# Five of sixteen scan states get their input as a product with a diagonal of B, and the output stage runs in another order

### What does this kernel compute?

```python
def step(h, inp):                       # 4 directions, 256 channels, 16 states, 65,536 steps
    ut, dt, bt, ct = inp
    dA = jnp.exp(dt[..., None] * A4)
    h = dA * h + (dt * ut)[..., None] * bt[:, :, None, :]
    y = jnp.einsum('bkdn,bkn->bkd', h, ct)
    return (h, y)
...
y = out_y[:, 0] + inv_y[:, 0] + wh_y + invwh_y
y = (y - mu) * jax.lax.rsqrt(var + LN_EPS) * ln_w + ln_b
y = y * jax.nn.silu(z)
return y @ W_out.T                      # and x is added to it
```

### Which lines change?

Two of the three ways of making a scan's input are replaced. For the states marked d and p, VectorE (three states, from PSUM) or GpSimd (two states, from SBUF) lays B on the diagonals of four 128x128 squares, and TensorE multiplies the transposed dt·u with them, which gives the input in PSUM without a transpose. The spread of B over the partitions is gone, and so is VectorE's product with it. Eleven states stay with ScalarE. Two pairs of ScalarE's instructions are joined into one each. In the output stage the shift of the layer norm comes before the gate on VectorE, and the copy of the result out of PSUM moves from ScalarE to VectorE.

```diff
-    WAYS = "SVSSSGSSSGVSSSSS"
+    WAYS = "SSSdSSdSdSSSSpSp"
     by_scalar = [n for n in range(NS) if WAYS[n] == "S"]
-    by_pool = [n for n in range(NS) if WAYS[n] == "G"]
-    by_vector = [n for n in range(NS) if WAYS[n] == "V"]
-    turned_ways = [n for n in range(NS) if WAYS[n] != "V"]
-    PER_S, PER_G, PER_V, PER_T = len(by_scalar), len(by_pool), len(by_vector), len(turned_ways)
+    diag_by_vector = [n for n in range(NS) if WAYS[n] == "d"]
+    diag_by_pool = [n for n in range(NS) if WAYS[n] == "p"]
+    PER_S, PER_D, PER_P = len(by_scalar), len(diag_by_vector), len(diag_by_pool)
...
+    diag_d, diag_p = sb("diag_d", [P, PER_D, CH, P]), sb("diag_p", [P, 2, CH, P])
...
-    B_ps = f_ps[:, 1, :]
...
-        def make_bT(tile, n):
-            wait(pool, duT_copied, tile.upto(2, 2))
+        def make_diag(tile, n):
             wait(pool, BT_copied, tile.upto(1, 1))
-            wait(pool, bT_turned[1], turned_before(tile, by_pool, n, 1))
-            nc.gpsimd.tensor_tensor(bT_g[:, :, :], duT[:, tile.j, :, :],
-                                    BT[:, tile.j, :, n:n + 1].to_broadcast([P, CH, 2 * P]), ALU.mult).then_inc(bT_g_made, 1)
+            wait(pool, b_turned[1], turned_before(tile, diag_by_pool, n, 2))
+            nc.gpsimd.tensor_tensor(diag_p[:, (tile.j * PER_P + diag_by_pool.index(n)) % 2, :, :], ident[:, :].unsqueeze(1).to_broadcast([P, CH, P]),
+                                    BT[:, tile.j, :, n:n + 1].to_broadcast([P, CH, P]), ALU.mult).then_inc(diag_p_made, 1)
...
-        def absolute(tile, half):
-            wait(act, dtraw_made, tile.upto(2, half + 1))
-            wait(act, dt_made, tile.upto(2, half - 1))
-            nc.scalar.activation(spl[:, half, :], f_ps[:, half, :], ACT.Abs).then_inc(absed, 1)
+        def absolute(tile):
+            wait(act, dtraw_made, tile.upto(2, 2))
+            wait(act, dt_made, tile.upto(2, 0))
+            nc.scalar.activation(spl[:, :, :], f_ps[:, :, :], ACT.Abs).then_inc(absed, 1)
...
+        def copy_duT(tile):
+            wait(act, du_turned, tile.upto(2, 2))
+            wait(act, b_turned[1], tile.upto(NS, -NS))
+            nc.scalar.activation(duT[:, tile.j, :, :].rearrange("p (b c) d -> p b (c d)", b=2),
+                                 f_ps[:, :, :], ACT.Copy).then_inc(duT_copied, 1)
...
-        def make_dBu(tile, n):
-            at = by_vector.index(n)
-            wait(dve, B_spread, tile.upto(PER_V, at + 1))
-            wait(dve, du_made, tile.upto(1, 1))
-            wait(dve, scanned[1], tile.upto(NS, n - 1))
-            nc.vector.tensor_tensor(b_ps[:, n % 2, :, :], du[:, tile.j, :, :],
-                                    B_ps.unsqueeze(1).to_broadcast([P, 2, T]), ALU.mult).then_inc(dBu_made, 1)
+        def make_diags(tile):
+            wait(dve, b_turned[1], tile.upto(NS, diag_by_vector[-1] + 1 - NS))
+            for d, n in enumerate(diag_by_vector):
+                B_of_n = f_ps[:, 0, 0:CH * ROWS].rearrange("p (c r) -> p c r", r=ROWS)[:, :, ROW_B + n:ROW_B + n + 1]
+                ins = nc.vector.tensor_tensor(diag_d[:, d, :, :], ident[:, :].unsqueeze(1).to_broadcast([P, CH, P]),
+                                              B_of_n.to_broadcast([P, CH, P]), ALU.mult)
+            ins.then_inc(diag_d_made, 1)
...
+        front = {7: (lambda t: make_dt(t, 0), lambda t: make_dt(t, 1)), 9: (copy_BT, make_diags)}
...
+            elif WAYS[n] == "p":
+                diag = diag_p[:, (tile.j * PER_P + diag_by_pool.index(n)) % 2, :, :]
+                wait(pe, diag_p_made, tile.upto(PER_P, diag_by_pool.index(n) + 1))
             else:
-                here = bT_g[:, :, :]
-                wait(pe, bT_g_made, tile.upto(PER_G, by_pool.index(n) + 1))
+                diag = diag_d[:, diag_by_vector.index(n), :, :]
+                wait(pe, diag_d_made, tile.upto(1, 1))
+            wait(pe, duT_copied, tile.upto(1, 1))
             for half in range(2):
                 wait(pe, scanned[half], tile.upto(NS, n - 1))
                 for c in range(CH):
-                    ins = nc.tensor.transpose(b_ps[:, n % 2, half, c * P:(c + 1) * P],
-                                              here[:, c, half * P:(half + 1) * P], ident[:, :])
-                ins.then_inc(bT_turned[half], 1)
-
-        def spread_B(tile, n):
-            at = by_vector.index(n)
-            wait(pe, xd_copied, tile.upto(1, 1))
-            wait(pe, dBu_made, tile.upto(PER_V, at))
-            if at < early_V:
-                wait(pe, duT_copied, tile.upto(2, 2))
-            elif tile.after():
-                wait(pe, dt_made, tile.upto(2, 4))
-            nc.tensor.matmul(B_ps, sel[ROW_B:ROW_B + NS, at, :], xd[ROW_B:ROW_B + NS, tile.j, :],
-                             start=True, stop=True).then_inc(B_spread, 1)
+                    to = b_ps[:, n % 2, half, c * P:(c + 1) * P]
+                    channels = slice(half * P, (half + 1) * P)
+                    if WAYS[n] == "S":
+                        ins = nc.tensor.transpose(to, here[:, c, channels], ident[:, :])
+                    else:
+                        ins = nc.tensor.matmul(to, duT[:, tile.j, c, channels], diag[:, c, :], start=True, stop=True)
+                ins.then_inc(b_turned[half], 1)
...
-                there = ahead(tile, n + 2)
-                if there and there[1] in by_vector:
-                    spread_B(*there)
                 there = ahead(tile, n + 1)
-                if there and there[1] in turned_ways:
-                    turn_bT(*there)
+                if there:
+                    turn_b(*there)
...
+        def copy_out(t):
+            wait(dve, out_made, t.upto(1, 1))
+            wait(dve, stored[t.j], t.loads() - 16)
+            nc.vector.tensor_copy(res[:, t.j, :, :], o_ps[:, t.j, :, :]).then_inc(res_made, 1)
+
         def body(t):
             norm_x(t)
+            if back(t, 1):
+                make_shift(back(t, 1))
             measure(t)
             wait(dve, measured, t.upto(1, 1))
+            if back(t, 3):
+                copy_out(back(t, 3))
+            average(t)
             if back(t, 2):
                 gate(back(t, 2))
-            average(t)
-            if back(t, 1):
-                make_shift(back(t, 1))
 
         for_tiles(dve, tiles, J, body, alone=2)
-        make_shift(Tile(tiles // J - 1, J - 1, J))
-        for j in (J - 2, J - 1):
-            gate(Tile(tiles // J - 1, j, J))
+        last = Tile(tiles // J - 1, J - 1, J)
+        make_shift(last)
+        copy_out(last.moved(-2))
+        for t in (last.moved(-1), last):
+            gate(t)
+            copy_out(t)
...
-        def copy_out(t):
-            wait(act, out_made, t.upto(1, 1))
-            wait(act, stored[t.j], t.loads() - 16)
-            nc.scalar.activation(res[:, t.j, :, :], o_ps[:, t.j, :, :], ACT.Copy).then_inc(res_made, 1)
...
-            if back(t, 2):
-                copy_out(back(t, 2))
```

More of the change, by code:

```diff
@@ L1093, in scan_phase @@
     duT = sb("duT", [P, 2, CH, 2 * P])
-    bT_s, bT_g = sb("bT_s", [P, 2, CH, 2 * P]), sb("bT_g", [P, CH, 2 * P])
+    bT_s = sb("bT_s", [P, 2, CH, 2 * P])
+    diag_d, diag_p = sb("diag_d", [P, PER_D, CH, P]), sb("diag_p", [P, 2, CH, P])
     dA = sb("dA", [P, ND, 2, T])
@@ L1101, in scan_phase @@
     xp = sb("xp", [P, DIRS, 2, ROWS])
-    by_rows = sb("by_rows", [ROW_B + NS, DIRS * 2 * P])
-    dtw = by_rows[ROW_DT:ROW_DT + R + 1, :].rearrange("r (k s p) -> r k s p", k=DIRS, s=2)
+    dtw = sb("dtw", [R + 1, DIRS, 2, P])
     one_row = sb("one_row", [ROWS, 1])
-    sel = by_rows[:, 0:PER_V * P].rearrange("r (v p) -> r v p", p=P)
     Dk = sb("Dk", [P, DIRS, 2])
@@ L1125, in scan_phase @@
     du_turned, duT_copied = sem("du_turned"), sem("duT_copied")
-    bT_s_made, bT_g_made = sem("bT_s_made"), sem("bT_g_made")
-    bT_turned = [sem(f"bT_turned{half}") for half in range(2)]
-    B_spread, dBu_made = sem("B_spread"), sem("dBu_made")
+    bT_s_made = sem("bT_s_made")
+    b_turned = [sem(f"b_turned{half}") for half in range(2)]
+    diag_d_made, diag_p_made = sem("diag_d_made"), sem("diag_p_made")
     dA_made, hC_made, y_summed = sem("dA_made"), sem("hC_made"), sem("y_summed")
@@ L1135, in scan_phase @@
     RAW_AT = 3
-    early_V = sum(n - 2 <= RAW_AT for n in by_vector)
-    def turned_upto(tile, n):
-        return tile.upto(PER_T, turned_ways.index(n) + 1)
     def turned_before(tile, of, n, room):
         at = of.index(n) - room
-        return turned_upto(tile, of[at]) if at >= 0 else tile.upto(PER_T, turned_ways.index(of[at]) + 1 - PER_T)
+        return tile.upto(NS, of[at] + 1) if at >= 0 else tile.upto(NS, of[at] + 1 - NS)
     def ahead(tile, n):
@@ L1238, in _ @@
         pool.wait_ge(built, 2)
[L1239 to L1243, removed]
         def make_du(tile):
@@ L1248, in make_du @@
             wait(pool, du_turned, tile.upto(2, -2))
-            wait(pool, dBu_made, tile.upto(PER_V, -PER_V))
             nc.gpsimd.tensor_tensor(du[:, tile.j, :, :], dt[:, tile.j, :, :], u[:, tile.j, :, :], ALU.mult)\
```

(52 more changed lines are left out.)

### Where does the old version spend its time?

One profiled execution on the slowest core, in us unless ns is written; L12 is line 12 of the kernel. 1 busy time (PEld: TensorE's weight loads), 2 busy tenths in 40 slices (PEclk: granted clock), 3 DMA queues, 4 the chain that ended last, 5 costly groups with the idle time before them and its releaser, 6 DMA issues. The chain is left out here.

```text
span 27064.5 us, 569704 instructions
## 1 busy us (share of the span) xinstructions
PE 23280.6 (86%) x165188; PEld 18346.9 (68%) x165188; DVE 25056.8 (93%) x29020; ACT 25502.2 (94%) x51455; POOL 23169.8 (86%) x10977
## 2 busy tenths in 40 slices
PE   7998988888888888888888888888888888888887
PEld 4555457777777777777777776666666676767665
DVE  5776989999999999999999999999999999999985
ACT  6887579999999999999999999999999999999987
POOL 2111059999999999999999999999999999999984
PEclk8999999999999999999999999999999999999999
DMA  5111533333333333333333333333333333333347
GB/s 172 45 45 48 173 135 120 119 120 120 119 120 120 119 120 120 119 120 120 119 121 120 131 133 134 133 134 132 134 132 134 132 135 132 134 132 134 134 160 225
DMA packets 1633937, 3414.48 MB, mean 126 GB/s; under 512 B 262496, under 2 KB 854880, under 8 KB 1625576
## 3 DMA queue, kind: packets, MB, share of 16 engines
q1 hardware_dynamic: 1542632, 3210.00, 35.9%
q0 software_dynamic: 23552, 168.85, 1.5%
q10 hardware_dynamic: 67584, 33.56, 0.4%
HBM read 2890.26 MB, written 521.67 MB: 126 GB/s over the span
## 5 line engine op out<-in xcount | busy, mean ns | idle before, releaser
L1409 DVE TENSOR_TENSOR_SCAN sc_h<-sc_dA,sc_h,sc_b_ps 128x512 f32<-128x512 f32 x16256 | 19380.1, 1258 | 145.4 <-ACT sc_dA L1331 85.3
L1259 POOL TENSOR_TENSOR sc_hC<-sc_h,sc_Cb 128x1024 f32<-128x1024 f32 x8192 | 19169.4, 2379 | 260.1 <-DVE sc_h L1409 253.6
L1331 ACT ACTIVATE sc_dA<-sc_dt,sc_A 128x512 f32<-128x512 f32 x16384 | 10667.5, 714 | 0.0
L1342 ACT ACTIVATE sc_bT_s<-sc_duT,sc_BT 128x256 f32<-128x256 f32 x24576 | 10436.3, 500 | 231.3 <-PE sc_b_ps L1495 231.3
L1516 PE MATMUL sc_y_ps<-sc_ident,sc_hC 128*128 128x128 f32 x65536 | 8898.8, 283 | 1.7 <-POOL sc_hC L1259 1.2
L1495 PE MATMUL sc_b_ps<-sc_ident,sc_bT_s 128*128 128x128 f32 x49152 | 6761.1, 278 | 2339.7 <-ACT sc_bT_s L1342 1992.7
L1495 PEld LDWEIGHTS sc_b_ps<-sc_ident,sc_bT_s 128*128 128x128 f32 x49152 | 5386.4, 141 | 4261.3 <-issue 2659.4
L1516 PEld LDWEIGHTS sc_y_ps<-sc_ident,sc_hC 128*128 128x128 f32 x65536 | 7847.9, 147 | 2.3 <-POOL sc_hC L1259 1.8
L1267 POOL TENSOR_TENSOR sc_bT_g<-sc_duT,sc_BT 128x1024 f32<-128x1024 f32 x1024 | 1958.3, 1912 | 0.0
L1507 PE MATMUL sc_f_ps<-sc_xd,sc_by_rows 16*128 16x512 f32 x2048 | 1197.9, 665 | 822.2 <-DVE sc_dt L1379 821.4
L1495 PEld LDWEIGHTS sc_b_ps<-sc_ident,sc_bT_g 128*128 128x128 f32 x8192 | 1025.0, 157 | 826.8 <-DVE sc_h L1409 521.4
(11 more groups left out here) (162 smaller groups left out, 19103.4 us busy)
## 6 DMA issues: line engine op xcount, KB each, us to landing
sc_Cb<-C_scratch SPq DMA_DIRECT2D x4096, 512.0 KB, 3.6
sc_u<-u_scratch SPq DMA_DIRECT2D x512, 512.0 KB, 4.4
y_scratch<-sc_yo SPq DMA_DIRECT2D x512, 512.0 KB, 3.3
sc_yp<-y_scratch SPq DMA_DIRECT2D x256, 512.0 KB, 4.2
u_scratch<-cv_us POOLq DMA_DIRECT2D x32, 2048.0 KB, 6.5
u_scratch<-cv_uc POOLq DMA_DIRECT2D x32, 2048.0 KB, 6.5
ou_ya<-y_scratch SPq DMA_DIRECT2D x128, 512.0 KB, 4.0
ou_yb<-y_scratch SPq DMA_DIRECT2D x128, 512.0 KB, 4.9
```

Of the source, the lines that this page charges most:

```text
L1259: nc.gpsimd.tensor_tensor(hC[:, n % NH, :, :], h[:, n, :, :], Cb[:, piece % NC, n % QS, :].unsqueeze(1).to_broadcast([P, 2, T]), ALU.mult)\
L1331: ins = nc.scalar.activation(dA[:, n % ND, half, :], dt[:, tile.j, half, :], ACT.Exp, scale=A[:, tile.k, half, n:n + 1])
L1342: ins = nc.scalar.activation(bT_s[:, (tile.j * PER_S + at) % 2, c, :], duT[:, tile.j, c, :], ACT.Copy, scale=BT[:, tile.j, c, n:n + 1])
L1409: nc.vector.tensor_tensor_scan(tile.along(h[:, n, half, :]), tile.along(dA[:, n % ND, half, :]), tile.along(b_ps[:, n % 2, half, :]), star ...
```

### What were the times without the change?

| | us |
|---|---|
| median of 3 executions | 27048.79 (27048.58 to 27060.26) |
| profiled execution, its own time | 27066.17 |
| its span | 27064.5 |
| busy: TensorE / VectorE / ScalarE / GpSimd | 23280.6 / 25056.8 / 25502.2 / 23169.8 |
| scans (L1409) | 19380.1 busy, 1258 ns each |
| weighing by C (L1259) | 19169.4 busy, 2379 ns each |
| VectorE's products with the spread B (L1395) | 1258.5 busy, 1229 ns each |
| GpSimd's products for two states (L1267) | 1958.3 busy, 1912 ns each |
| in the 440 us from 20000 us: TensorE / VectorE / ScalarE / GpSimd | 373.27 / 431.02 / 437.58 / 438.54 |
| granted clock of TensorE in that stretch | 0.96 |

### What was predicted before the run?

VectorE was taken to pace the scan stage; -0.75 - 0.2 + 0.9 us per tile, about zero, was put at -25 us over 512 tiles. With 50 us from the output stage it predicted 26,980 us, range 26,650 to 27,330.

### Did it help?

The kernel now needs 1.2% more time.

The changed kernel takes 27373.67 us (median of 4 executions, 27367.38 to 27379.19) against 27048.78 us: ratio 1.0117, 95% interval 1.0105 to 1.0129. It is 325 us slower; the forecast was 26980 us, and the result lies 44 us above the end of its range.

What follows compares the result with a forecast made beforehand.

Steps and rivals of the forecast that it cites:

- VectorE's own work: Scan stage, per tile: loses two products, 2.46 us, gains three diagonals, about 1.9 us; net 0.55 us less, perhaps 0.75.
- The copy of y was to wait: Scan stage: state 6's products stand directly ahead of the last sum, so VectorE's copy waits about 0.9 us longer, near 1.6.
- fits into idle time: TensorE, scan stage: most of about 4.5 us added per tile goes into idle time, but not state 6.
- the other waits of VectorE: Scan stage: ScalarE turns 11 states, GpSimd's two products halve; neither should then hold VectorE, worth perhaps 0.2 us.
- The premise that VectorE sets the pace: Scan stage: every engine nearly full, a tile is VectorE's own work plus what TensorE makes it wait; 512 tiles.
- The rival named: Scan stage: TensorE, almost without idle time, delays the copy of y by 1.6 instead of 0.9 us, about 27,330 us.
- The output stage was to gain 50 us: Output stage: ScalarE's 72.3 us wait for the shift is broken, VectorE has room for the copy out; 50 us taken.
- The wait for the shift: Output stage: ScalarE waits 72.3 us for the shift behind VectorE's gate; putting the shift first breaks that loop.

### Why was the prediction wrong?

The main cause: taking its work in a fixed order, TensorE runs 20.6 us without a gap from the product of state 15 to the last sum of a tile's y, and three true products, 1.78 to 1.89 us each where a turn takes 0.87 us, now stand in that row. VectorE waits for the row twice in each tile: 0.94 us for the turn of state 5, near its end, and 1.50 us for the last sum, before the copy of y. VectorE's waits in the scan stage, whatever ended them, went from 1.14 to 2.46 us per tile (before: 320, 145 and 119 us ahead of the copy, the scans and its products, over 512 tiles; after: 767 and 493 us). TensorE ended about 0.7 us of the 1.14, and nearly all of the 2.46. That is 1.32 us more waiting against 0.75 us of work saved, 0.57 us per tile, 294 of the 313 us between the profiled executions.

- VectorE's own work was forecast to fall by 0.55 us and, with scans overlapping better, 0.75 us. The tile grew by 0.57 us while the waits grew by 1.32 us, so the work fell by 0.75 us. Right. Three diagonals took 1.87 us where 1.9 us was forecast.
- The copy of y was to wait about 0.9 us longer, near 1.6 us, since the product of state 6 stands directly ahead of the last sum. It waited 1.50 us on average, 0.87 us more. Right, and tested: with the products moved from states 6 and 8 to 7 and 9, so that a turn stands there again, the wait was 0.59 us and the kernel took 27082.1 us.
- The step that failed is that most of TensorE's added work "fits into idle time", put at nothing, with the other waits of VectorE falling by 0.2 us. They rose by 0.45 us. The 0.17 us that ScalarE had cost did go, as forecast, but a new wait of 0.94 us for TensorE came before the scan of state 5, while 0.28 us before the scans and 0.23 us before the removed products were all that there was to lose. Only the product of state 6 had been counted in VectorE's way. In the trace the row starts much earlier, at the product of state 15, which waits 0.59 us for GpSimd's diagonal. With the two diagonals made two states sooner the kernel took 27199.6 us, 174 us less, and in the first two directions a tile took 0.56 us less. That the products of states 15 and 3 are what delays the turn of state 5 follows from their order and length; no run took one of them out of the row.
- The premise that VectorE sets the pace in the scan stage held only in part. In 4000 us of the last directions of the kernel before, GpSimd was busy 3981 us, ScalarE 3977 us and VectorE 3916 us.
- The rival named, that TensorE delays the copy by 1.6 instead of 0.9 us, with 27330 us, came near in its number but not in its place: the copy waited 0.87 us longer, and the rest stood before the scan of state 5. That 27330 us came so near is partly luck: it put 39 us too much into the scan stage (333 against 294 us) and 70 us too little into the output stage (a gain of 50 us against a loss of 20). Slower by over 0.2% had been given a chance of 0.36.
- It is the place and not the amount of TensorE's work. Eight turns repeated for state 5, ahead of the last sum, made 27880.8 us, 507 us more; the same repeated for state 11, behind the copy, 27361.4 us, 12 us less.
- How much the wait before the copy hid is shown by moving the copy one state later. The changed kernel then took 26554.5 us and the kernel before 26953.2 us: 399 us, 0.78 us per tile, close to the 0.75 us of work that VectorE lost. That this work is the reason isn't shown: in the kernel before with the later copy GpSimd was busy all of 4000 us in the last directions, and the change relieves GpSimd too (its two products of 1912 ns per tile became two diagonals of 1056 ns).
- The output stage was to gain 50 us and lost 20. The wait for the shift did go (81.5 us to nothing), but ScalarE's wait for TensorE's turned y grew from 86.7 to 271.3 us, VectorE and GpSimd slowed each other (below), and the granted clock was 0.97 instead of 1.00. Which of them holds the stage was not isolated by a run.

### What carries over to other kernels?

When work moves to an engine with idle time, don't add up its idle time over the tile: follow its instructions in order from the last place where it waits to the result that the pacing engine needs, and count what stands in between. Eight turns put behind that result cost nothing here, and the same eight ahead of it cost at least their full length. If the engine that waits has other work ready, moving its wait one step later is worth trying first: one line gave 819 us here, but only 108 us in the kernel before, where the wait was shorter and GpSimd and ScalarE had hardly any idle time.

### What did the runs show of the hardware that was not expected?

TensorE's clock fell in some kernels and not in others. The kernel before ran at 0.96 in its last directions, the changed one at 1.00, and the one with the products moved from states 6 and 8 to 7 and 9 at 0.96 to 0.97: there the tile shown had about 3 us at 0.50 after waits of 1.56 and 0.52 us. The Trainium skill, "TensorE: Matmul & The Clock Gate", section "What's actually happening", says that the clock has a half-rate state after idleness and a full one after busy time; the two levels, 0.50 and 1.00 here, agree. The changed kernel, timeline and window, waited 1.57 and 0.52 us at the same place and kept 1.00:

```profile
20042.55 0.66 PE L1473 MATMUL sc_b_ps<-sc_ident,sc_bT_s 128*128 128x128 f32 x4 [1.57 <-DVE sc_h L1388]
```

```profile
20044.00:20046.00 2.00, 2.00 (x21) 2.00 (x20) 2.00 (x3) 1.48 (x4) 2.00 (x3) 1.00 0.26 100
```

So these waits alone don't tell which tile is hit; what does stays open.

In the output stage a tiny VectorE instruction stretched when it met one of GpSimd's. VectorE, changed kernel:

```profile
26705.71 1.74 DVE L1631 TENSOR_SCALAR ou_var<-ou_mv 128x4 f32<-128x4 f32 x1
...
26718.78 0.17 DVE L1631 TENSOR_SCALAR ou_var<-ou_mv 128x4 f32<-128x4 f32 x1
```

GpSimd:

```profile
26705.08 2.35 POOL L1599 TENSOR_TENSOR ou_y<-ou_ya,ou_yb 128x1024 f32<-128x1024 f32 x1 [4.32 <-DMA ou_yb<-y_scratch]
```

The same 128x4 instruction took 1.74 us, ending at 26707.45 as GpSimd's addition ended at 26707.43, and 0.17 us where no addition ran; of its 128 executions the 34 that started outside GpSimd's additions took 0.17 us each. Its mean went from 181 to 1095 ns with the new order, and GpSimd's power (128x4) from 1030 to 1681 ns. The Trainium skill, "GPSIMD Engine Reference", section "Key points", says that GpSimd shares its SBUF interfaces with VectorE, with contention where the VectorE instruction runs in a two-port mode or has two inputs in SBUF. The trace agrees that the two hold each other up, 1.74 against 0.17 us; whether this instruction runs in such a mode no row here shows. An order of work can bring the two together.
